# Eight triangular inverses of a gated delta rule: one natural inverse in a changing column order, with masked products over 128 columns of several heads

### Which function is being tuned?

```python
def gated_delta_rule(q, k, v, g, beta):
    S0 = jnp.zeros((B, HV, DK, DV), q.dtype)
    def step(S, inp):
        qt, kt, vt, gt, bt = inp
        S = S * jnp.exp(gt)[..., None, None]
        kv = jnp.einsum('bhk,bhkv->bhv', kt, S)
        delta = (vt - kv) * bt[..., None]
        S = S + jnp.einsum('bhk,bhv->bhkv', kt, delta)
        o = jnp.einsum('bhk,bhkv->bhv', qt, S)
        return (S, o)
    ...
...
q, k, v, z = jnp.split(qkvz, [KEY_DIM, 2 * KEY_DIM, 2 * KEY_DIM + VAL_DIM], axis=-1)
...
mixed = jax.nn.silu(causal_dwconv(mixed, conv_w))
...
core = gated_delta_rule(q, k, v, g, beta)
core = core * jax.lax.rsqrt(jnp.mean(core * core, -1, keepdims=True) + EPS) * gate_norm_w
core = core * jax.nn.silu(z.reshape(B, S, HV, DV))
```

### Which lines change?

Only one inverse per head is kept, X. The columns of four heads lie in one row of 512 whose order changes twice (`low_order`, `high_order`, `next_columns`), so that at every level the 128 first (or second) halves of all block pairs, of several heads, are 128 columns at a fixed stride of 1, 2 or 4 elements. A level multiplies two such groups of A's columns with two groups of X's (per half b), transposes two groups of X, masks the product against cross terms between blocks and heads, and multiplies and subtracts. A 128-column mask for each level comes by a DMA of its own, 832 columns in place of 320 in the early table. ScalarE copies the transposes of every level and the columns that a reordering leaves as they are; GpSimd no longer clears `steps`, and makes the reordered copy of A for levels 4 to 6. The products after the inverse are regrouped: (X^T-side times attention) first, then the values. Semaphores of single uses are merged.

```diff
-BLOCK_LEVEL = 5
-V_LEVELS = (4, 5)
+V_LEVELS = (5, 6)
...
+LEVELS_N = P // 2 + P * (LEVELS - 1)
...
         AW = R1[:, 0:2048].rearrange("p (h a t) -> p h a t", h=HV, a=2)
         DT = R1[:, 2048:3072].rearrange("p (h t) -> p h t", h=HV)
         gstrict = R1[:, 3072:4096].rearrange("p (h t) -> p h t", h=HV)
-        X = R1[:, 4096:5120].rearrange("p (h t) -> p h t", h=HV)
-        Y = R1[:, 5120:6144].rearrange("p (h t) -> p h t", h=HV)
+        XT2 = R1[:, 5120:5632].rearrange("p (g t) -> p g t", t=P)
+        Tm = R1[:, 5632:6144].rearrange("p (g t) -> p g t", t=P)
+        XL = [R1[:, 4096:5120], R2[:, 6144:7168], R1[:, 4096:5120]]
+        AL = [R1[:, 2048:3072], R2[:, 2048:3072]]
+        X = XL[2].rearrange("p (h t) -> p h t", h=HV)
...
         qkvT = R2[:, 0:2048].rearrange("p (c t) -> p c t", c=NCH)
...
-        steps = [R2[:, 4096 + 1024 * i:5120 + 1024 * i].rearrange("p (h t) -> p h t", h=HV) for i in range(2)]
-        delta = R2[:, 6144:7168].rearrange("p (h t) -> p h t", h=HV)
+        Z = R2[:, 6144:7168].rearrange("p (h t) -> p h t", h=HV)
...
-        def block_pairs(bs):
-
-            return [(slice(r, r + bs), slice(r + bs, r + 2 * bs)) for r in range(0, P, 2 * bs)]
+        def level_columns(t, b, lv, z):
+
+            t = t[:, 512 * b:512 * b + 512]
+            if lv % 3 == 1:
+                return t.rearrange("p (f z i) -> p f z i", f=2, z=2)[:, :, z, :]
+            if lv % 3 == 2:
+                return t.rearrange("p (z i f) -> p z f i", f=2, z=2)[:, z, :, :]
+            return t.rearrange("p (i f z) -> p z f i", f=2, z=2)[:, z, :, :]
+
+        def next_columns(t, b, z):
+
+            return t[:, 512 * b:512 * b + 512].rearrange("p (c f z i) -> p z f i c", c=2, f=2, z=2)[:, z, :, :, :]
+
+        def low_order(t, b):
+
+            return t[:, 512 * b:512 * b + 512].rearrange("p (l h m) -> p h m l", l=8, h=4)
+
+        def high_order(t, b):
+
+            return t[:, 512 * b:512 * b + 512].rearrange("p (l h z) -> p h z l", l=64, h=4)
+
+        def level_state(lv):
+
+            return XL[(lv - 1) // 3], AL[(lv - 1) // 3]
+
+        def split(t):
+
+            return t.rearrange("p f (i c) -> p f i c", c=2)
...
             early_part(2, "tables_in")
+            sp.dma_start(level_sb, levels).then_inc(s["tables_in"], 16)
...
-            nc.gpsimd.tensor_copy(Y, ident.rearrange("p (a t) -> p a t", a=1).to_broadcast([P, HV, P])).then_inc(s["y_ident"], 1)
-
-            for i in range(2):
-                nc.gpsimd.memset(steps[i], 0.0).then_inc(s["steps_zeroed"], 1)
+            for b in range(2):
+                nc.gpsimd.tensor_copy(low_order(XL[0], b), ident.rearrange("p (a m l) -> p a m l", a=1, l=8).to_broadcast([P, 4, 16, 8]))\
+                    .then_inc(s["x_ident"], 1)
...
             for b in range(2):
+                if b == 1:
+                    pool.wait_ge(s["n2_done"], 2)
+                    for i in range(2):
+                        pool.wait_ge(s["aw_done"], 4 * i + 4)
+                        nc.gpsimd.tensor_copy(high_order(AL[1], i), AW[:, 4 * i:4 * i + 4, 0, :].rearrange("p h (z l) -> p h z l", z=2))\
+                            .then_inc(s["al_high"], 1)
...
-
-            for lv in range(3, LEVELS):
-                pool.wait_ge(s["ty_mm"], 2 * (lv - 2))
-                nc.gpsimd.memset(steps[lv % 2], 0.0).then_inc(s["steps_zeroed"], 1)
...
+            project_z(1)
             pe.wait_ge(s["raw_v"], 2)
             for b in range(2):
-                pe.wait_ge(s["y_init"], b + 1)
-                transposes([(bank[3 + b][:, k * P:(k + 1) * P], Y[:, 4 * b + k, :]) for k in range(4)], s["x_T"])
-                if b == 0:
-                    project_z(1)
+                pe.wait_ge(s["aw_done"], 4 * b + 4)
+                transposes([(bank[3 + b][:, k * P:(k + 1) * P], AW[:, 4 * b + k, 0, :]) for k in range(4)], s["an_T"])
             pe.wait_ge(s["n2_read"], 1)
+
+            def value_transposes(b):
+                pe.wait_ge(s["zs_done"], 2)
+                pe.wait_ge(s["silu_done"], 3 + b)
+                transposes([(bank[5 + b][:, k * P:(k + 1) * P], qkvT[:, 2 * HK + 4 * b + k, :]) for k in range(4)], s["vT_done"])
+
             for lv in range(1, LEVELS):
-                bs = 2 ** lv
+                state, pairs = level_state(lv)
                 for b in range(2):
-
                     if lv == 1:
-                        pe.wait_ge(s["x_init"], b + 1)
-                    else:
-                        pe.wait_ge(x_done[b], lv - 1)
...
+                        pe.wait_ge(s["al_low"], b + 1)
+                    if lv == 4:
+                        pe.wait_ge(s["al_high"], b + 1)
+                        pe.wait_ge(s["xc_done"], b + 1)
+                    pe.wait_ge(s["x_done"], 2 * (lv - 1) + b + 1)
+                    for f in range(2):
+                        last = nc.tensor.matmul(bank[0 if b == 0 else 7][:, f * P:(f + 1) * P],
+                                                level_columns(pairs, b, lv, 1)[:, f, :], level_columns(state, b, lv, 0)[:, f, :], start=True, stop=True)
                     last.then_inc(s["t_mm"], 1)
+                    transposes([(bank[3 + b][:, f * P:(f + 1) * P], level_columns(state, b, lv, 1)[:, f, :]) for f in range(2)], s["xt_T"])
                 for b in range(2):
-
                     pe.wait_ge(s["t_done"], 2 * (lv - 1) + b + 1)
-                    st = steps[lv % 2]
-                    for k in range(4):
-                        h = 4 * b + k
...
+                    pe.wait_ge(s["xt_done"], 2 * (lv - 1) + b + 1)
+                    for g in (2 * b, 2 * b + 1):
+                        last = nc.tensor.matmul(bank[1 + b][:, g % 2 * P:(g % 2 + 1) * P], XT2[:, g, :], Tm[:, g, :], start=True, stop=True)
+                    last.then_inc(s["xx_mm"], 1)
+                if lv in V_LEVELS:
+                    value_transposes(V_LEVELS.index(lv))
+            for b in range(2):
+                pe.wait_ge(s["x_done"], 2 * (LEVELS - 1) + b + 1)
+                pe.wait_ge(s["xc_done"], 2 + b + 1)
                 for k in range(4):
-                    last = nc.tensor.matmul(bank[3 + b][:, k * P:(k + 1) * P], Y[:, 4 * b + k, :], Bv[:, 4 * b + k, :], start=True, stop=True)
-                last.then_inc(s["delta_mm"], 1)
-            for b in range(2):
-                pe.wait_ge(s["delta_done"], b + 1)
+                    last = nc.tensor.matmul(bank[3 + b][:, k * P:(k + 1) * P], X[:, 4 * b + k, :], AW[:, 4 * b + k, 1, :], start=True, stop=True)
+                last.then_inc(s["zt_mm"], 1)
+            for b in range(2):
+                pe.wait_ge(s["zt_done"], b + 1)
+                pe.wait_ge(s["bv_done"], b + 1)
                 for k in range(4):
-                    last = nc.tensor.matmul(bank[5 + b][:, k * P:(k + 1) * P], AW[:, 4 * b + k, 1, :], delta[:, 4 * b + k, :], start=True, stop=True)
+                    last = nc.tensor.matmul(bank[5 + b][:, k * P:(k + 1) * P], Z[:, 4 * b + k, :], Bv[:, 4 * b + k, :], start=True, stop=True)
                 last.then_inc(s["o_mm"], 1)
...
@@ -834,41 +845,49 @@
                     nc.scalar.activation(s_("beta"), s_("ba", 0, HV), ACT.Tanh, scale=0.5).then_inc(s["beta_done"], 1)
                 act.wait_ge(s["proj_bank"], 3 + i)
...
 
-            def copy_x(lv):
-
-                act.wait_ge(s["x_T"], 2 * lv + 1)
-                nc.scalar.activation(X[:, 0:4, :], bank[3][:, :].rearrange("p (h t) -> p h t", h=4), ACT.Copy).then_inc(x_done[0], 1)
...
-            for b in range(2):
+            def silu_z(b):
                 act.wait_ge(s["z_done"], b + 1)
                 nc.scalar.activation(zs[:, 4 * b:4 * b + 4, :], bank[5 + b][:, :].rearrange("p (h t) -> p h t", h=4), ACT.Silu).then_inc(s["zs_done"], 1)
 
+            def copy_xt(lv):
+
+                for b in range(2):
+                    act.wait_ge(s["xt_T"], 2 * (lv - 1) + b + 1)
+                    nc.scalar.activation(XT2[:, 2 * b:2 * b + 2, :], bank[3 + b][:, 0:2 * P].rearrange("p (g t) -> p g t", t=P), ACT.Copy)\
+                        .then_inc(s["xt_done"], 1)
+
+            def keep_columns(lv):
+
+                for b in range(2):
+                    nc.scalar.activation(next_columns(XL[lv // 3], b, 1), split(level_columns(XL[lv // 3 - 1], b, lv, 1)), ACT.Copy).then_inc(s["xc_done"], 1)
+
+            for b in range(2):
+                act.wait_ge(s["aw_done"], 4 * b + 4)
+                nc.scalar.activation(low_order(AL[0], b), AW[:, 4 * b:4 * b + 4, 0, :].rearrange("p h (m l) -> p h m l", l=8), ACT.Copy)\
+                    .then_inc(s["al_low"], 1)
+            silu_v(0)
+            copy_xt(1)
+            silu_z(0)
+            copy_xt(2)
+            silu_z(1)
+            copy_xt(3)
+            keep_columns(3)
+            copy_xt(4)
+            silu_v(1)
             act.wait_ge(s["kn_in"], 1)
-            link(nc.scalar.activation(s_("kn"), s_("n2", HK, 2 * HK), ACT.Sqrt, bias=s_("eps", 2, 3)))
-            for lv in (4, 5):
```

(166 more changed lines are left out.)

41 lines of the change are left out of this document (17 added, 24 removed).

### Where does the old version spend its time?

One profiled execution on the slowest core, in us unless ns is written; L12 is line 12 of the kernel. 1 busy time (PEld: TensorE's weight loads), 2 busy tenths in 40 slices (PEclk: granted clock), 3 DMA queues, 4 the chain that ended last, 5 costly groups with the idle time before them and its releaser, 6 DMA issues.

```text
span 248.7 us, 4375 instructions
## 1 busy us (share of the span) xinstructions
PE 233.7 (94%) x1657; PEld 196.8 (79%) x1657; DVE 139.7 (56%) x320; ACT 131.1 (53%) x245; POOL 107.8 (43%) x67
## 2 busy tenths in 40 slices
PE   8989999999999988799959998999999999999994
PEld 7647777777777766699738997986579999999994
DVE  3155555555555546247793446354432749877784
ACT  5255555555555584268602052564433747966660
POOL 1066666666666664405799411000000334644451
PEclk9999999999999999999979999999999999999999
DMA  6999999999999935997000000000000276990000
GB/s 223 389 425 416 416 422 412 420 420 417 422 419 373 420 131 182 423 420 326 1 4 0 1 3 0 3 0 4 0 0 0 65 269 217 402 376 30 0 3 21
DMA packets 8388, 52.67 MB, mean 212 GB/s; under 512 B 937, under 2 KB 1202, under 8 KB 6322
## 3 DMA queue, kind: packets, MB, share of 16 engines
q1 hardware_dynamic: 8370, 52.43, 52.9%
HBM read 52.29 MB, written 0.13 MB: 211 GB/s over the span
## 4 chain that ended last, share of the span: by engine, by line
PE 80%; DVE 8%; DMA 6%; ACT 2%; issue 1%; SPq 1%; ACTq 0%; DVEq 0%
PE psum L393 36%; PE psum L461 13%; PE psum L388 8%; PE psum L703 8%; DMA late_sb<-in_ctx_T 6%; PE psum L575 3%; PE psum L589 3%; PE psum L384 2%; PE psum L627 1%; PE psum L654 1%; PE psum L523 1%; PE psum L611 1%; DVE w_lo L1256 1%; PE psum L683 1%; DVE ring L1106 1%
## 5 line engine op out<-in xcount | busy, mean ns | idle before, releaser
L326 POOL TENSOR_TENSOR ctx_lo<-ring,ctx_hi 128x1792 fp32r<-128x1792 f32 x13 | 52.5, 4035 | 39.8 <-ACT ctx_hi L767 39.8
L376 POOL TENSOR_TENSOR h_lo<-ring,h_hi 128x512 fp32r<-128x512 f32 x16 | 24.7, 1544 | 67.6 <-ACT h_hi L930 61.5
L393 PE MATMUL psum<-late_sb,work 128*128 128x448 f32 x112 | 44.7, 542 | 1.2 <-DMA late_sb<-in_ctx_T 1.2
L393 PEld LDWEIGHTS psum<-late_sb,work 128*128 128x128 f32 x112 | 20.2, 190 | 18.0 <-issue 17.5
L774 ACT ACTIVATE probsT_hi<-psum 128x512 fp32r<-128x512 f32 (+1 forms) x28 | 13.7, 542 | 31.8 <-PE psum L388 31.8
L990 DVE TENSOR_REDUCE smalls<-psum 128x1 f32<-128x896 f32 x14 | 15.3, 1091 | 23.1 <-PE psum L393 23.1
L393 PE MATMUL psum<-xT,late_sb 128*128 128x128 f32 x224 | 26.2, 276 | 0.1
L393 PEld LDWEIGHTS psum<-xT,late_sb 128*128 128x128 f32 x224 | 25.5, 192 | 0.3 <-DVE xT L1226 0.3
L767 ACT ACTIVATE ctx_hi<-ring 128x1792 fp32r<-128x1792 f32 x13 | 22.1, 1698 | 2.7 <-DMA ring<-in_ctx 2.7
L461 PE MATMUL psum<-ctx_hi,probsT_hi 128*128 128x256 f32 x98 | 20.6, 326 | 2.5 <-DVE probsT_lo L1014 2.5
L461 PEld LDWEIGHTS psum<-ctx_hi,probsT_hi 128*128 128x128 f32 x98 | 14.5, 191 | 7.3 <-issue 7.3
(11 more groups left out here) (230 smaller groups left out, 432.7 us busy)
## 6 DMA issues: line engine op xcount, KB each, us to landing
late_sb<-in_ctx_T SPq DMA_DIRECT2D x14, 896.0 KB, 13.1
ring<-in_ctx SPq DMA_DIRECT2D x14, 896.0 KB, 11.8
late_sb<-in_late SPq DMA_DIRECT2D x10, 825.0 KB, 11.6
late_sb<-in_experts SPq DMA_DIRECT2D x8, 1024.0 KB, 6.3
late_slots<-in_experts SPq DMA_DIRECT2D x8, 1024.0 KB, 7.9
early_sb<-in_early SPq DMA_DIRECT2D x1, 625.0 KB, 18.5
early_sb<-in_early SPq DMA_DIRECT2D x1, 512.0 KB, 3.6
early_sb<-in_early SPq DMA_DIRECT2D x1, 200.0 KB, 2.5
```

The source lines that it names most:

```text
L326: nc.gpsimd.tensor_tensor(ctxNv[1][:, r % 2], ring[:, r], ctxNv[0][:, r % 2], ALU.subtract).then_inc(s["ctx_lo"], 1)
L376: nc.gpsimd.tensor_tensor(hT[1][:, e % 2, at, :], h32[:, at, :], hT[0][:, e % 2, at, :], ALU.subtract).then_inc(s["h_lo_done"], 1)
L393: last = nc.tensor.matmul(o, lhs(c), rhs(c), start=(c == 0), stop=(c == n - 1))
```

### What were the times without the change?

| | before |
|---|---|
| time, median of 3 runs (lowest to highest) | 250.93 us (250.61 to 251.03) |
| the profiled execution's own time | 250.47 us |
| its span in the profile | 248.7 us |
| TensorE busy, matmuls / weight loads | 233.7 / 196.8 us |
| VectorE, ScalarE, GpSimd busy | 139.7, 131.1, 107.8 us |
| granted TensorE clock, 124 to 131 us | 0.76 |
| granted TensorE clock, 131 to 163 us | 1.00 |
| TensorE waiting for a DMA before the context products | 1.2 us in 2 waits |
| DMA rate in most slices of the context stage | 412 to 425 GB/s |

### Faster or slower?

The kernel now needs 3.8% less time.

| | before | after |
|---|---|---|
| time, median (lowest to highest, runs) | 250.98 us (250.61 to 251.48, 4) | 241.43 us (240.61 to 242.70, 4) |
| ratio, 95% interval | | 0.9623 (0.9574 to 0.9671) |
| span in the profile | 248.7 us | 240.1 us |
| TensorE busy, passes | 233.7 us, 1657 | 226.5 us, 1513 |
| granted TensorE clock, 124 to 131 us | 0.76 | 1.00 |

What follows compares the result with a forecast made beforehand. TensorE was taken to bound the levels: 128.9 + 15.6 + 2.1 + 0.6 = 147.2 us instead of 157.68, 10.5 less; after 0.6 us each for DMA and clock, net 9.3. Forecast 241.6 us, between 239.3 and 244.8.

Steps and rivals of the forecast that it cites:

- Main cause: Levels of the inverses: TensorE passes set the pace, about 0.12 us each for 64 or 128 columns; a level took 4.9 us.
- Head of the stage: Before level 1: VectorE drops two slow operations per half, z's second projection fills TensorE's 3.2 us; start near 128.3 us.
- Length of a level: Each level: 0.98 + 0.98 + 0.45 = 2.4 us of TensorE, about 2.6 with mask, copy and subtraction.
- way to slower: Four of six levels: weight loads and permuted copies at strides take 3 us more each, ending near 253.5 us; slower 0.04.
- Wait for the value convolution: ScalarE's silus before copies: 0.6 us at level 1, about 2.1 at level 5; convolution ends near 140 us, not 137.9.
- Six equal levels: All six levels of the inverses counted at about 2.6 us each, 15.6 us together.
- Allowances for DMA and clock: Up to 0.6 us for the mask table's added 262 KB, perhaps 0.6 us for a clock falling in level 5's stall.

### Why the prediction came out right, and which of its steps did not

**Main cause, right.** The prediction said that each doubling level of the inverses is paced by TensorE passes, which cost the same for 64 columns as for 128, so half the passes and half the transposes shorten a level. Levels 1 to 4 fell from 19.8 to 12.9 us. That passes set the pace is shown by adding them again: with every product of the levels issued twice, and all else of the change kept, the kernel took 250.96 us, a ratio of 1.0012 (0.9989 to 1.0036) to the kernel before, and all of the 9.5 us were gone. In that run a level is an unbroken row of TensorE instructions, 0.112 us for a pass in levels 1, 2, 4 and 5. These levels are the fair measure, as the doubling also repeated slow passes in levels 3 and 6, and the exact match with the kernel before is chance. Levels 1, 2 and 4 took 14.9 us before, 12.3 with doubled products and 8.8 as changed. So halved passes give 3.5 of their 6.1 us; the rest is dropped transposes, a subtraction that stood exposed ahead of them, and 0.44 us of value transposes that moved from level 4 to level 6.

**Head of the stage, right in sum, wrong in one reason.** The prediction put the start of level 1 about 3.3 us earlier, at 128.3 us, because VectorE drops two slow operations per half and because the projection of z fills a gap of TensorE. It started at 128.79; counted from VectorE's first write of A, 5.2 us instead of 8.3. With the projection put back between the transposes that distance was 5.17 us and the kernel took 241.27 us against 241.43, so the fill is worth nothing. The traces show two things instead. VectorE's operations between A and level 1 were 0.98 and 1.35 us on half 0, and are 0.43 and 0.60 now. And before, transposes and projection followed those operations of half 0, 4.3 us of TensorE with a granted clock of 0.76 from 124 to 131 us (the projection alone 2.77 us, where it takes 1.88 at a clock of 1.00); now the transposes read A itself, and they and the projection run beside VectorE's writing of it. How the gain divides between the two was read from the traces and not tested by a run.

**Length of a level, too low.** It was put at 2.4 us of TensorE and 2.6 in all. A pass costs 0.112 us and not 0.12 (in the kernel before, too, the first product of level 1 took 1.79 us for 16 passes), which makes 2.24 us of TensorE, but the mask, the copy and the subtraction leave 0.5 us open, not 0.2: levels 2 and 4 take 2.77 us. Over six levels that is 1.0 us.

**Operands at a stride, left out of the sum.** The prediction named slow strided operands only as its way to slower, at 3 us for each of four levels. Levels 2 and 5, at a stride of two elements, are not slow. Levels 3 and 6, at a stride of four, take 4.03 and 4.20 us. With both operands of their first product read contiguously they took 3.02 and 3.05, so the stride costs 1.0 and 1.15 us; with one operand alone contiguous a pass still took 0.23 us. This was the largest term that the sum lacked.

**Wait for the value convolution, over-sized.** The prediction gave 0.6 us to the first value silu in front of level 1's copies and 2.1 us to the second with its table load and square root in front of level 5's. Its times for the convolution were right (forecast near 140 us, measured 140.2). But level 5 was reached at 141.64 us and not at 139.3, so most of that wait had passed. With both silus moved behind the copies the six levels were only 0.5 us shorter. With the strided operands of levels 3 and 6 read contiguously, level 3 was fast and the wait came back: level 5 grew from 3.28 to 3.80 us, and the chain of waits ran through the convolution, the silu and the table load. Two misses covered one another.

**Levels 5 and 6, together slower, not seen ahead.** Six equal levels were counted. Before, levels 5 and 6 used 32x32 and 64x64 blocks, with instructions of 199 and 228 ns that overlap (16 of them in 0.45 and 1.31 us), and took 3.95 and 2.44 us. Now they take 3.28 and 4.20. The 1.15 us of the stride in level 6 and the 0.44 us of value transposes that came from level 4 are more than this 1.1 us; without them the two levels would not be longer than before. The six levels went from 26.2 to 20.3 us, and what they gained lies in levels 1 to 4 alone.

**Allowances for DMA and clock, not needed.** 0.6 us for the larger mask table does not show: the decay product ahead of the stage starts at 114.5 to 115.5 us in the changed kernel and six variants of it, all with the table, 115.0 on average, and at 114.9 in the one trace of the kernel before. The 0.6 us for a clock falling in the stall of level 5 did not come: the granted clock from 138 to 149 us is 1.00, and from 124 to 131 us it is 1.00 where it was 0.76.

In sum, 18.9 us were forecast from the start of level 1 to the product behind the inverses and 20.3 were measured. That is 6 x 2.77 = 16.6, 2.2 for the stride, 0.5 for the silus, and 1.0 for value transposes and slower reordering (the last term is what remains). Level 1 also started 0.5 us later than forecast. Of these 1.9 us too few, 1.2 were balanced by the allowances that were not needed, so the product behind the inverses came 0.7 us later than forecast with them. The spans of the two profiled executions differ by 8.6 us, the medians by 9.5. That 9.3 lies so near 9.5 is therefore luck in part.

### What carries over to other kernels?

Where a product's time does not depend on its moving columns, count passes: packing the columns of several heads into one product and masking away the cross terms, with one inverse kept in place of two, took such levels from 4.9 to 2.8 us. Look at each level by itself, since levels 5 and 6, where the kernel before multiplied block by block with short passes that overlap, together gained nothing: 6.4 us before and 7.5 after, the stride of level 6 and the moved transposes included. When columns are kept in an order that makes them strided, a stride of two fp32 elements was free and one of four was not; to see it, both operands had to be made contiguous, as the stride of either one alone kept the pass slow. And a wait that is forecast for one point has to be judged with the slower work ahead of it.

### What did the runs show of the hardware?

A weight load of 128 fp32 columns takes 190 ns at a stride of one element, about 197 at two and 326 to 335 ns at four. A pass costs 0.11 us with both operands contiguous or at a stride of two, 0.23 with either one at four, and 0.26 with both at four. Transposes of columns at a stride of four kept their pace of 0.11 us, although their loads took about 210 ns, against 142 contiguous and 198 at a stride of two.

The Trainium skill, "SBUF — State Buffer", section "Specifications (TRN2)", says that SBUF has lines of 16 bytes and that at least two hits in a line are needed for full bandwidth. By that rule fp32 at a stride of two keeps two hits in a line and at a stride of four has one; the products agree with it, with 0.11 and 0.23 us per pass, and the transposes do not, at 0.11 us.

VectorE's subtraction of 128x256 took 0.42 us in the plain levels and 0.63 to 0.64 us in levels 3 and 6, where it writes into the new column order. ScalarE's copy of 128x256 from PSUM took 0.38 us, the one within SBUF that reorders columns 0.67 to 0.69; within SBUF, 128x512 took 0.62 us in its silu of plain columns and 1.11 in the copy that reorders A.

In the kernel before, TensorE stood 3.2 us at the head of the stage, and the granted clock of 124 to 131 us was 0.76, a mean of the levels 2.4 and 1.2 GHz. In the changed kernel with the projection put back, 0.84 and 0.58 us of standing in the same place left it at 1.00.
